# Unread TensorE products in two waits of a four-layer tower kernel, between attention and the expert loop

## The chip, the cores and the metric

One Trainium2 chip, of which the kernel uses one core. The metric is the device time of one execution in microseconds; of several runs the median counts. TensorE is PE in the rows, VectorE DVE, ScalarE ACT, GpSimd POOL, SyncE SP.

## What is computed

2048 tokens of width 64 go through an embedding lookup and four residual layers: a gated state-space (Mamba) block, a tree of small experts chosen by the sign of a score, attention with 8 heads of width 64 and a strict causal mask, and a top-2 mixture of 16 experts with hidden width 128. The change lies between the last two. Cut to that part, the reference reads:

```python
h = h + _L1_attn_ref(_layernorm(h), Wq, bq, Wk, bk, Wv, bv, Wu, bu)
x = _layernorm(h)
gate_logits = x @ gate_w + gate_b                       # 16 logits for each token
topk_vals, topk_idx = jax.lax.top_k(gate_logits, 2)
topk_w = jax.nn.softmax(topk_vals, axis=-1)
hid = jax.nn.relu(jnp.einsum('bsh,ehf->bsef', x, w1) + b1)
expert_out = jnp.einsum('bsef,efh->bseh', hid, w2) + b2
moe = jnp.sum(topk_w[..., None] * take_along_axis(expert_out, topk_idx), axis=2)
y = x + moe
h = h + (y - mean(y)) / jnp.sqrt(var(y) + 1e-5) * gamma + beta
```

## The kernel before

The kernel is written engine by engine. Each engine has one program, executed in order, and the programs meet in named semaphores: an instruction increments one with `then_inc`, and an engine waits with `wait_ge`. There is no planner; the order of each engine is the order in the text.

Tokens lie in 16 tiles of 128 (`NT`), or in 4 chunks of 512 (`NCH`, `BANK` = 512). PSUM is one tensor `ps` of 8 banks of 128 x 512 floats. `ident` is a 128 x 128 identity in fp32, and `xt` holds the transposed tokens, 128 x 2048 in fp32; its rows 0 to 63 are written again by `turned` (L1207).

Attention runs over 32 units (head, chunk). A unit's last steps are a copy of its sums from bank 6 or 5 to `ot` on ScalarE (L1379), eight recorded matmuls of the output projection on TensorE (`project`, L1083), and three small operations on VectorE that add the head to `h3` (`add_head`, L1854 to L1864).

From there to the expert loop the order is a single series:

1. VectorE clears two tiles and normalises `h3` into `xn` (`layernorm`, L1447 to L1462, with one square root on ScalarE at L1202).
2. TensorE transposes the 16 tiles of `xn` into banks 0 to 3 (`turn_tokens(3)`, L783), after `s_xn`.
3. ScalarE copies the four banks into `xt` (`turned(3)`, L1207), and afterwards into `x1` (L1392) for the experts.
4. TensorE multiplies each tile by the gate weights, 16 columns each (L1125), into bank 4, and transposes `b1` (L1127).
5. VectorE finds the two largest logits, forms the gate weights `ge` and their three bf16 parts `g3` (L1904 to L1940), and computes the low parts of `x1` (L1947). It sets `s_g` and `s_xl`.
6. TensorE multiplies `g3` by a bf16 identity and transposes `ge`, for each of the 16 tiles (L1134, L1135).
7. VectorE copies the four banks into `bc` (L1952), and ScalarE four into `gT` (L1401).
8. The expert loop begins: for each of 4 chunks and 16 experts `up` (L1148, L1153) and `down` (L1162), with the biases of a chunk at L1180, while ScalarE, VectorE and GpSimd handle the hidden values. Banks 6 and 7 are written by VectorE in this loop.

An fp32 product is recorded as two matmuls. fp32 transposes are recorded as one each.

Of the kernel before, what the change touches and what calls it, by code (L numbers as in the profile page):

```python
# [32 lines left out]
BANK = 512  # L33
# [18 lines left out]
def tower_kernel(nc, a, out):  # L52
# [35 lines left out]
    with ExitStack() as ctx:  # L88
        def sb(name, shape, dt=F32):
            return ctx.enter_context(nc.sbuf_tensor(name, shape, dt))  # L90
# [4 lines left out]
        ps = ctx.enter_context(nc.psum_tensor("ps", [P, 8, BANK], F32))  # L95
# [52 lines left out]
        ident = sb("ident", [P, P])  # L148
# [20 lines left out]
        xt = sb("xt", [P, T])  # L169
# [309 lines left out]
        UNITS = [(h, ic) for h in range(NH) for ic in range(NCH)]  # L479
        NU = len(UNITS)  # L480
        FIRST = [sum(4 * (ic + 1) for _, ic in UNITS[:n]) for n in range(NU + 1)]
        STEPS = [(n, k) for n, (_, ic) in enumerate(UNITS) for k in range(4 * (ic + 1))]
        NS_ALL, HEAD = len(STEPS), FIRST[NCH]

# [287 lines left out]
        def _(pe):  # L772
# [2 lines left out]

            XN = ((1, 2), (3, 4), (5, 6), (7, 7))

            def turn_tokens(k):

                for c in range(NT):  # L780
                    if c % HT == 0:
                        pe.wait_ge(s_xn, XN[k][c // HT])
                    last = pe.transpose(ps[0:E, c // TPC, (c % TPC) * P:(c % TPC + 1) * P], xn[:, c, :], ident[:, :])  # L783
                    if c % TPC == TPC - 1:
                        last.then_inc(s_xtp, 1)
# [16 lines left out]
            pe.matmul(ps[:, 6, 0:DI], xpw[0:RK, :], dtwT[:, :], start=True, stop=True).then_inc(s_wdp, 1)  # L802

            turn_tokens(0)

            pe.wait_ge(s_wds, 1)
            pe.wait_ge(s_pad, 1)
            for c in range(NCH + 1):
                if c < NCH:
# [5 lines left out]
                    for k in range(2):  # L815
                        pe.matmul(ps[:, b, :], wconv[:, k, :], x2[:, c * BANK + 3 - 2 * k:c * BANK + 3 - 2 * k + BANK],
                                  start=(k == 0), stop=(k == 1))
                    pe.matmul(ps[:, b + 1, :], wz[:, :], x2[:, c * BANK + 3:c * BANK + 3 + BANK], start=True, stop=True)
                    pe.matmul(ps[0:E, b + 2, :], wg[:, :], x2[:, c * BANK + 3:c * BANK + 3 + BANK],
                              start=True, stop=True).then_inc(s_in, 1)  # L820
# [64 lines left out]
            for k in range(2):  # L885
                m = pe.transpose(ps[0:E, 7, k * P:(k + 1) * P], w1n[:, k, :], ident[:, :])
            m.then_inc(s_w1p, 1)
            turn_tokens(1)
            pe.wait_ge(s_w1T, 1)
            for c in range(NT):  # L890
# [90 lines left out]
            for k, w in enumerate((wqk[:, 0, :], wqk[:, 1, :], wv[:, :])):  # L981
                for h in range(NH):
                    m = pe.matmul(ps[0:E, 4 + k, h * E:(h + 1) * E], w[0:E + 1, h * E:(h + 1) * E], vdrop[:, :],
                                  start=True, stop=True)
                m.then_inc(s_vw, 1)
            for k, bank in ((0, 3), (2, 7)):
                pe.wait_ge(s_vwt, 2 if k == 0 else 3)
                for h in range(NH):
                    hs = slice(h * E, (h + 1) * E)
                    m = pe.matmul(ps[0:E, bank, hs], turned_w[:, k, hs], wu[0:E, h, 0:E] if k else turned_w[:, 1, hs],  # L990
                                  start=True, stop=True)
# [126 lines left out]
                    n_projected += 1  # L1118


            turn_tokens(3)
            pe.wait_ge(s_xt, 3 * NCH)
            pe.wait_ge(s_we, N_WE)
            for c in range(NT):
                m = pe.matmul(ps[:, 4, c * NE:(c + 1) * NE], xt[:, c * P:(c + 1) * P], gw[:, :], start=True, stop=True)  # L1125
            m.then_inc(s_lg, 1)
            pe.transpose(ps[:, 5, 0:NE], b1[:, :], ident[0:NE, 0:NE]).then_inc(s_b1p, 1)  # L1127

            pe.wait_ge(s_g, 1)
            pe.wait_ge(s_b1T, 1)  # L1130
# [891 lines left out]
```

## Time and profile before

| | us |
|---|---|
| three runs | 1012.29, 1016.67, 1018.91 |
| median | 1016.67 |
| the profiled execution, its own time | 1018.24 |
| its span | 1016.5 |
| TensorE busy in the span | 794.8 (78%) |
| VectorE busy | 676.0 (67%) |
| GpSimd busy | 635.0 (62%) |
| ScalarE busy | 594.8 (59%) |
| mean granted TensorE clock | 0.895 |

How the rows are read. The chain of work that ended last is followed back from the last instruction, at each step to what released it; a row gives start, duration, engine, tile and line. A timeline row gives start and duration in us, engine, line, operation, output and inputs, partitions, the shape, the count of merged instructions, and in square brackets the idle time before it and what ended it. A row of the windows gives a stretch from start to end, its length, then for PE, its weight loads (PEld), DVE, ACT and POOL the busy time with the number of instructions that began, and at last the granted TensorE clock as a share of full speed (1.00 is 2.4 GHz, 0.50 is 1.2 GHz; a value between is a mean over the stretch), the DMA share and GB/s. Ends of matmuls are modelled: back to back, the starts tell more than the durations. On the page, each digit of section 2 is one fortieth of the span, 25.4 us.

### The profile page before, as it was taken

The numbers are of one execution on the slowest core, as the hardware profiler recorded it, in microseconds if no ns is written. First come the engines' busy times: TensorE is split into PE (matmuls) and PEld (weight loads), VectorE is DVE, ScalarE is ACT, GpSimd is POOL, SyncE is SP. The second block draws the span as 40 slices with busy tenths as digits, with TensorE's granted clock in tenths as the row PEclk, the third lists the DMA queues.
The fourth block names the chain that finished last, engine by engine and source line by source line (L and its number), as shares of the span: only waits on it lengthen the run. The fifth ranks groups of instructions, "written<-read, shape, count | busy, mean of one in ns | idle before, by whom it ended". The sixth has DMA issues, their size and how long they took to land.

```text
span 1016.5 us, 13228 instructions
## 1 busy us (share of the span) xinstructions
PE 794.8 (78%) x3959; PEld 553.5 (54%) x3960; DVE 676.0 (67%) x1251; ACT 594.8 (59%) x1163; POOL 635.0 (62%) x586
## 2 busy tenths in 40 slices
PE   1648888851559990799999999999999999349993
PEld 1212222231559980476767777677777676245662
DVE  5368999968736645576667676666666762557776
ACT  3446666642424422467776777777767678238882
POOL 7105666610766616278888888989888889405662
PEclk9978999976659975699999999999999999659996
DMA  3600000057010000000000000000000000000000
GB/s 26 138 0 1 0 1 1 1 74 117 19 56 17 15 16 16 1 1 1 1 2 1 1 1 2 1 1 1 1 1 2 0 2 1 0 0 1 1 1 21
DMA packets 32154, 13.74 MB, mean 14 GB/s; under 512 B 27154, under 2 KB 30359, under 8 KB 32090
## 3 DMA queue, kind: packets, MB, share of 16 engines
q1 hardware_dynamic: 30554, 11.29, 5.9%
q0 software_dynamic: 1536, 1.67, 1.3%
q8 instruction: 30, 0.49, 0.2%
q14 instruction: 34, 0.28, 0.1%
HBM read 9.52 MB, written 3.44 MB: 13 GB/s over the span
## 4 chain that ended last, share of the span: by engine, by line
PE 55%; POOL 15%; DVE 15%; ACT 7%; issue 5%; DMA 2%; POOLq 0%; SPq 0%; ACTq 0%; DVEq 0%
POOL arena L652 7%; PE ps L1026 7%; PE ps L1052 6%; PE ps L1071 5%; PE ps L955 5%; PE ps L1053 5%; PE ps L1073 5%; ACT late L1275 3%; PE ps L1162 3%; PE ps L1148 3%; PE ps L936 2%; PE ps L1083 2%; POOL plo L728 2%; POOL slots_x L682 2%; DVE mx L1834 1%
## 5 line engine op out<-in xcount | busy, mean ns | idle before, releaser
L728 POOL TENSOR_TENSOR plo<-arena,phi 128x512 fp32r<-128x512 f32 (+1 forms) x320 | 361.8, 1130 | 68.7 <-ACT arena L1373 32.9
L1834 DVE TENSOR_REDUCE mx<-ps 128x1 f32<-128x512 f32 (+2 forms) x320 | 189.0, 608 | 104.0 <-PE ps L1026 57.5
L1372 ACT ACTIVATE phi<-ps 128x512 fp32r<-128x512 f32 (+1 forms) x320 | 173.1, 541 | 124.8 <-PE ps L1053 76.0
L1373 ACT ACTIVATE arena<-ps 128x512 f32<-128x512 f32 (+1 forms) x320 | 172.2, 538 | 0.0
L652 POOL TENSOR_TENSOR arena<-arena,late 128x512 f32<-128x512 f32 x64 | 81.1, 1268 | 97.8 <-DVE arena L1588 66.2
L1052 PE MATMUL ps<-qk 128*128 128x512 f32 (+1 forms) x320 | 126.4, 395 | 1.9 <-DVE qk L1848 1.9
L1071 PE MATMUL ps<-phi,vx 128*128 128x512 f32 (+1 forms) x320 | 125.4, 392 | 0.0
L1026 PE MATMUL ps<-qk 128*128 128x512 f32 (+2 forms) x320 | 122.2, 397 | 1.4 <-DVE qk L1825 1.4
L1073 PE MATMUL ps<-plo,vx 128*128 128x512 f32 (+1 forms) x320 | 118.3, 370 | 2.7 <-POOL plo L728 2.5
L1053 PE MATMUL ps<-qk 128*128 128x512 f32 (+1 forms) x320 | 117.3, 367 | 0.0
L854 PE MATMUL ps<-arena,ident 128*128 128x512 f32 x128 | 72.3, 647 | 21.7 <-POOL arena L652 21.6
L1588 DVE TENSOR_TENSOR_SCAN arena<-ps,arena 128x512 f32<-128x512 f32 x64 | 80.6, 1261 | 0.0
L1073 PEld LDWEIGHTS ps<-plo,vx 128*128 128x128 f32 x320 | 60.8, 190 | 15.8 <-POOL plo L728 7.7
L767 POOL TENSOR_TENSOR qk<-arena,qk 128x512 fp32r<-128x512 f32 x32 | 41.3, 1290 | 44.0 <-ACT qk L1411 42.7
L1052 PEld LDWEIGHTS ps<-qk 128*128 128x128 f32 x320 | 61.8, 193 | 11.8 <-DVE qk L1848 2.3
L1026 PEld LDWEIGHTS ps<-qk 128*128 128x128 f32 x320 | 61.8, 195 | 11.8 <-issue 3.8
L1071 PEld LDWEIGHTS ps<-phi,vx 128*128 128x128 f32 x320 | 62.0, 194 | 8.4
L1053 PEld LDWEIGHTS ps<-qk 128*128 128x128 f32 x320 | 61.0, 190 | 7.6
L1275 ACT ACTIVATE late<-ps 128x512 f32<-128x512 f32 x64 | 38.2, 597 | 43.1 <-POOL arena L652 42.4
L695 POOL TENSOR_TENSOR arena<-arena 128x768 f32 (+1 forms) x32 | 46.4, 1473 | 25.5 <-PE ps L936 21.3
L1162 PE MATMUL ps<-qk 128*128 128x512 f32 x128 | 51.5, 489 | 0.7 <-POOL qk L767 0.7
L1424 ACT ACTIVATE arena<-ps,b1T 128x512 f32<-128x512 f32 x64 | 44.0, 690 | 11.7 <-PE ps L1148 11.7
(354 smaller groups left out, 1561.1 us busy)
## 6 DMA issues: line engine op xcount, KB each, us to landing
w2a_raw<-in_L_ffn_w2s SPq DMA_DIRECT2D x7, 512.0 KB, 9.2
w<-in_L_ffn_w SPq DMA_DIRECT2D x3, 512.0 KB
slots_x<-arena SPq DMA_DIRECT2D x4, 304.0 KB, 3.1
arena<-slots_x SPq DMA_DIRECT2D x1, 912.0 KB, 4.6
w2a_raw<-in_L_ffn_w2s SPq DMA_DIRECT2D x2, 256.0 KB, 6.5
slots_y<-sq SPq DMA_DIRECT2D x4, 128.0 KB, 2.3
slots_y<-xn SPq DMA_DIRECT2D x4, 128.0 KB, 2.4
out_h<-xn SPq DMA_DIRECT2D x1, 512.0 KB, 3.8
```

The source lines that it names most:

```text
L652: pool.tensor_tensor(hc[:, g % 4, :], hs[:, g % DS, :], c_sb[:, g % 2, :], ALU.mult).then_inc(s_hc, 1)
L728: pool.tensor_tensor(plo[:, g % RING, lo:BANK], pt[:, g % RING, lo:BANK], phi[:, g % RING, lo:BANK].bitcast(F32), ALU.subtract).then_inc(s ...
L1026: m = pe.matmul(ps[:, g % 3, 0:w], q1[:, h % 2, q0:q0 + P], k1[:, jc * BANK:jc * BANK + w], start=True, stop=jc < ic)
L1052: pe.matmul(ps[:, bank, lo:BANK], k1[:, k * P:(k + 1) * P], q1[:, h % 2, qs], start=True, stop=False)
L1053: m = pe.matmul(ps[:, bank, lo:BANK], k2[:, k * P:(k + 1) * P], q2[:, h % 2, qs], start=False, stop=k < 4 * ic)
L1071: pe.matmul(ps[:, bank, lo:BANK], vx[:, k, :], phi[:, g % RING, lo:BANK], start=(k == 0), stop=False)
L1073: pe.matmul(ps[:, bank, lo:BANK], vx[:, k, :], plo[:, g % RING, lo:BANK], start=False, stop=last)\
L1162: m = pe.matmul(ps[:, 4 + c % 2, :], w2p[:, w, :, :].rearrange("p k e -> p (k e)"), hp[:, k, w % HR, :], start=False, stop=(w == NE - 1 an ...
L1372: act.activation(phi[:, g % RING, lo:BANK], ps[:, 3 + g % 2, lo:BANK], ACT.Exp)
L1373: act.activation(pt[:, g % RING, lo:BANK], ps[:, 3 + g % 2, lo:BANK], ACT.Exp).then_inc(s_ex, 1)
L1588: dve.tensor_tensor_scan(hs[:, k, :], ps[:, 4 + g % 2, :], dbu[:, g % 2, :], hs[:, k, BANK - 1:BANK] if c else 0.0, ALU.mult, ALU.add).the ...
L1834: dve.tensor_reduce(mx[:, n % 2, r, jc:jc + 1], ps[:, g % 3, 0:w], AX_X, ALU.max).then_inc(s_mxd, 1)
```

## The change

A helper `keep_warm(bank, n)` issues n products of the identity with the first 512 columns of `xt`, in fp32, all into the same PSUM bank, each starting and ending its own accumulation. Nothing reads the result. TensorE's program calls it twice: with 15 products into bank 6 after the last projection of attention and before `turn_tokens(3)`, and with 13 into bank 6 after the transpose of `b1` and before the wait for `s_g`. No semaphore is added or moved, and the other engines' programs are the same.

```diff
--- before.py
+++ after.py
@@ -775,6 +775,11 @@
 
             XN = ((1, 2), (3, 4), (5, 6), (7, 7))
 
+            def keep_warm(bank, n):
+
+                for _ in range(n):
+                    pe.matmul(ps[:, bank, :], ident[:, :], xt[:, 0:BANK], start=True, stop=True)
+
             def turn_tokens(k):
 
                 for c in range(NT):
@@ -1118,6 +1123,8 @@
                     n_projected += 1
 
 
+
+            keep_warm(6, 15)
             turn_tokens(3)
             pe.wait_ge(s_xt, 3 * NCH)
             pe.wait_ge(s_we, N_WE)
@@ -1125,6 +1132,8 @@
                 m = pe.matmul(ps[:, 4, c * NE:(c + 1) * NE], xt[:, c * P:(c + 1) * P], gw[:, :], start=True, stop=True)
             m.then_inc(s_lg, 1)
             pe.transpose(ps[:, 5, 0:NE], b1[:, :], ident[0:NE, 0:NE]).then_inc(s_b1p, 1)
+
+            keep_warm(6, 13)
 
             pe.wait_ge(s_g, 1)
             pe.wait_ge(s_b1T, 1)
```

## Rows read from the trace of the kernel before

**Rows 1.** The page: span, busy engines, granted clock in 40 slices, chain by engine.

```profile
span 1016.5 us, 13228 instructions
...
PE 794.8 (78%) x3959; PEld 553.5 (54%) x3960; DVE 676.0 (67%) x1251; ACT 594.8 (59%) x1163; POOL 635.0 (62%) x586
...
PEclk9978999976659975699999999999999999659996
...
PE 55%; POOL 15%; DVE 15%; ACT 7%; issue 5%; DMA 2%; POOLq 0%; SPq 0%; ACTq 0%; DVEq 0%
```

**Rows 2.** The chain of work that ended last, in order of time, 871 to 923 us.

```profile
871.70 1.98 PE ps L1083 x8
...
891.86 0.60 ACT xt L1207
...
906.90 2.49 DVE qk L1947 x4
...
914.89 0.70 DVE late L1952
...
915.63 0.75 PE ps L1148 x2
...
922.64 0.86 PE ps L1180 x2
```

**Rows 3.** TensorE's timeline between attention and the expert loop.

```profile
888.22 3.60 PE L783 MATMUL ps<-ident,xn 128*64 128x128 f32 x16 [14.55 <-DVEq L1902]
892.50 4.68 PE L1125 MATMUL ps<-gw,xt 128*128 128x16 f32 x32 [0.68 <-ACT xt L1207]
897.11 0.28 PE L1127 MATMUL ps<-ident,b 16*128 16x16 f32 x1
909.52 0.31 PE L1134 MATMUL ps<-identb,arena 128*96 128x128 bf16 x1 [12.13 <-DVE qk L1947]
```

**Rows 4.** One-microsecond windows, 869 to 917 us; after them most of the loop.

```profile
869.00:870.00 1.00, 0.56 (x2) 0.30 (x2) 0.00 (x0) 0.00 (x0) 0.92 (x2) 1.00 0.00 0
...
871.00:872.00 1.00, 0.31 (x3) 0.30 (x2) 0.00 (x0) 0.60 (x1) 0.00 (x0) 0.59 0.00 0
...
891.00:892.00 1.00, 0.82 (x4) 0.35 (x2) 0.00 (x0) 0.73 (x2) 0.00 (x0) 0.67 0.00 0
...
893.00:894.00 1.00, 1.00 (x12) 1.00 (x11) 0.00 (x0) 1.00 (x3) 0.00 (x0) 1.00 0.00 0
...
895.00:896.00 1.00, 1.00 (x8) 1.00 (x7) 0.00 (x0) 0.32 (x1) 0.61 (x1) 0.54 0.00 0
896.00:897.00 1.00, 1.00 (x6) 1.00 (x6) 0.00 (x0) 0.00 (x0) 1.00 (x1) 0.50 0.00 0
...
915.00:916.00 1.00, 0.37 (x2) 0.30 (x2) 0.57 (x1) 0.47 (x1) 0.00 (x0) 0.72 0.00 0
916.00:917.00 1.00, 1.00 (x6) 0.50 (x4) 0.00 (x0) 0.60 (x1) 0.00 (x0) 1.00 0.00 0
...
930.00:1000.00 70.00, 68.60 (x304) 46.18 (x303) 51.30 (x83) 56.96 (x97) 43.99 (x42) 1.00 0.00 1
```

**Rows 5.** TensorE's timeline at 77 us, the start of an earlier stage.

```profile
77.28 0.58 PE L863 MATMUL ps<-late,sel 96*128 96x512 bf16 x1 [10.03 <-DVE arena L1561]
```

**Rows 6.** The one-microsecond window at 86 us.

```profile
86.00:87.00 1.00, 1.00 (x4) 0.32 (x3) 1.00 (x1) 0.45 (x1) 0.00 (x0) 0.94 0.00 0
```

**Rows 7.** TensorE's timeline at 83 us, two fp32 records and the next matmul.

```profile
82.91 1.91 PE L854 MATMUL ps<-arena,ident 128*128 128x512 f32 x2
84.61 0.63 PE L863 MATMUL ps<-late,sel 96*128 96x512 bf16 x1
```

**Rows 8.** TensorE's timeline at 342 us, twelve fp32 transposes and the next matmul.

```profile
342.13 1.52 PE L936 MATMUL ps<-ident,arena 128*128 128x128 f32 x12
343.41 0.64 PE L955 MATMUL ps<-w2a,zr 128*128 x4
```

**Rows 9.** ScalarE's timeline, the four copies into x1.

```profile
892.35 2.03 ACT L1392 ACTIVATE qk<-ps 64x512 fp32r<-64x512 f32 x4
```

## The prediction

> **What bounds the kernel now.** I read the page first, for its span, its engine shares and its slices of time. TensorE is busy 78% of the span, and the chain that ended last runs through it for 55% [rows 1]. The reader should look at the PEclk line: the granted clock is near 9 in most slices and stands at 6 and 5 in slices 35 and 36 of 40, from 864 to 915 us. The second view was the chain in order of time, from the last head of attention to the expert loop [rows 2]. It goes from TensorE's last projection (871.70) over VectorE's sums and layer norm to the token transposes, ScalarE's copies, the gate logits, VectorE's gating, the gate transposes and VectorE's copies of them to the first expert product at 915.63. So in these 44 us everything is in series, and a part that gets shorter moves the end directly, while nothing else waits behind another engine. The third view was TensorE's timeline [rows 3]: idle 14.55 us before the token transposes (888.22) and 12.13 us before the gate transposes (909.52). VectorE fills both. The fourth was the table of one-microsecond windows [rows 4], which gives the granted clock: 1.00 until 871, then half (1.2 of 2.4 GHz) through the first idle time and nearly all token transposes; back at 1.00 late in window 891; down again in window 895, in the middle of the gate logits; half until window 915, the moment at which the expert loop begins. The loop itself runs at 1.00 with TensorE busy 68.60 of 70 us.
>
> The change can therefore only win in three pieces of TensorE work that run at half clock: the token transposes, the second part of the gate logits, and the gate transposes. The loop has nothing to gain. All the rest before 871 is untouched, since the new products stand behind it in TensorE's order.
>
> **Where the clock switches.** A window's mean clock gives the instant. Window 891 reads 0.67, so 0.66 us at half and 0.34 us at full: the rise is at 891.66, 3.4 us after TensorE resumed at 888.22. Window 915 reads 0.72: rise at 915.56, 6.0 us after 909.52. The longest case is elsewhere: TensorE resumed at 77.28 with small gaps and got its clock in window 86 (0.94), 8.8 us later [rows 5, 6]. Down: window 871 reads 0.59, a fall at 871.2, while the last matmuls of attention waited for GpSimd; window 895 reads 0.54, a fall at 895.1, 3.3 us after the last transposes, during matmuls of only 16 columns that are "busy" throughout.
>
> **What one added product costs.** It is an fp32 128x128 by 128x512 product, recorded as two matmuls. The nearest rows have the same form: a pair on the chain takes 0.86 us at full clock (L1180) [rows 2], and at half clock 1.70 us lie from the start of a pair at 82.91 to the next matmul at 84.61 [rows 7]. So n products take 0.86 n, plus half of the time C that passes at half clock. For C the rows give 3.4, 6.0 and 8.8 us; I take 4.5 for each stretch, near the low end, because these products leave no gap between them and the 8.8 us case had some. The products read `ident` and `xt` and write bank 6; the last reader of bank 6 (the copy to `ot` of the last but one unit) is past, and the first writer after is VectorE in the loop. So they add no wait on another engine, no DMA, nothing on SP or GpSimd; what queues behind them is TensorE's own work alone.
>
> **Stretch 1.** TensorE is free at 873.68 (871.70 + 1.98). 15 products: 15 x 0.86 = 12.9, plus 4.5/2 = 2.2, together 15.1 us, against 14.54 us until 888.22. They end 0.6 us late: **+0.6** (C = 3.4: +0.1; 6.0: +1.4; 8.8: +2.8).
>
> **Token transposes and copies.** Now 888.22 to 892.46, 4.24 us. The 16 transposes take 3.60 us at half clock, 0.21 each. Twelve fp32 transposes at full clock took 1.28 us (342.13 to 343.41), 0.107 each [rows 8]. So the first four and their latency need 0.6 us instead of 1.1, and then ScalarE is the limit: four copies of this shape back to back took 2.03 us in the `x1` copies, 0.51 each [rows 9]. 0.6 + 3 x 0.51 + 0.6 = 2.7 us: **-1.5**. The bounds are 0 and -1.5.
>
> **Gate logits (L1125).** Now 4.68 us for 32 matmuls. At full clock 12 stand in a window, at half 6 [rows 4]: 2.8 us if all at full, 5.3 if all at half. Between the last transposes (about 890.5) and the next product lie about 4 us of copies and of 16-column matmuls. The rows show a fall 3.3 us into just this kind of work, so I expect it again, somewhere in or after the logits. I take 4.0 us, the middle of both ends: **-0.7** (-1.9 to +0.6).
>
> **Stretch 2.** VectorE's gating needs 12.3 us from the end of the logits (897.20) to 909.52, and TensorE is free 0.2 us after it begins (L1127). After such a fall 13 products take 13 x 0.86 + 2.2 = 13.4, with the 0.2 us 13.6: **+1.3** (no fall: 11.4, hidden, 0; C = 3.4: +0.8; 6.0: +2.1; 8.8: +3.5).
>
> **Gate transposes and copies.** Now 909.52 to 915.63, 6.1 us. Each of 16 token groups takes 0.32 us at half clock (16 groups in 5.3 us), 0.16 at full. VectorE's first copy can then begin after 0.9 us, and its four copies of 0.70 follow one another; four such operations (L1947) took 2.49 us, 0.62 from start to start [rows 2], and I take 0.65: 0.9 + 3 x 0.65 + 0.7 = 3.6: **-2.5** (0 to -2.5).
>
> **The transposes, rule against row.** Window 891 shows the clock rising when nothing but L783 transposes had run since 888.22, and fp32 transposes at full clock ran in half the time [rows 4, 8]. The Trainium skill, "TensorE: Matmul & The Clock Gate", Part 4 (PE-mode transpose), says that the full clock does not engage for transposes, which do not count as busy in the same way. By that rule the two gains above would be nothing and the sum +1.2 us, by the rows -2.8 us; here the trace contradicts the rule, and it stays as a small rival.
>
> **Sum.** +0.6 - 1.5 - 0.7 + 1.3 - 2.5 = **-2.8 us**. The profiled execution took 1018.24 us (its span 1016.5, 1.7 around it), so it would take 1015.4. It lies 1.6 us above the median of the runs (1016.67); for the median I forecast **1013.9 us**, 0.3% less.
>
> **The rivals.**
> - *The clock stays up between the stretches.* The logits gain 1.9 and the second products are hidden: +0.6 - 1.5 - 1.9 + 0 - 2.5 = -5.3 us, 1011.4. For it: only some 4 us of thin work are left. Against: the fall at 895.1 came after 3.3 us of it.
> - *Late rise, slower than before.* The products keep to half clock so long that they overrun. The place is each stretch's end, the price 0.5 us per us of C in each. The sum changes sign where the mean C is above 4.5 + 2.8 = 7.3 us. With 8.8 in both, and nothing from the logits: +2.8 - 1.5 + 0 + 3.5 - 2.5 = +2.3, 1019.0. For it speaks the 8.8 us row; against it, that TensorE had gaps there. A fall just as the loop begins has a like size: 3.4 us at half in a loop in which TensorE is nearly full costs 1.7 us.
> - *Transposes gain nothing* (they lose or do not use the clock): +0.6 - 0.7 + 1.3 = +1.2, 1017.9.
> - *The change does not do what it says*: unread fp32 products never raise the clock. 15 x 1.70 = 25.5 against 14.54, 11.0 late; 13 x 1.70 + 0.2 = 22.3 against 12.3, 10.0 late; logits +0.6; together +21.6, 1038.3. Against it: the clock rose in window 86 among fp32 pairs and bf16 ones, and in 891 under fp32 transposes.
>
> **How the numbers follow.** Forecast 0.50; clock stays up 0.18; late rise or fall at the loop 0.18; transposes gain nothing 0.07; never raised 0.04; other 0.03. A measurement of this kernel tells about 1% (10 us) from no change, the three runs alone span 6.6 us. All cases but one lie within 6 us of before, so: faster by over 1% 0.04, within 1% 0.91, slower by over 1% 0.05. The range goes from 1009.0 (clock stays up, and some 2 us for the scatter of a median) to 1019.5 (late rise, a little scatter); the forecast's own bounds, with C from 3.4 to 6.0, and the logits from -1.9 to +0.6, are -5.0 to +0.1 us, 1011.7 to 1016.8.
>
> **What the profile of the changed kernel would show.** Windows at 1.00 from about 878 on, and L783 starting 0 to 1.5 us later than 888.22, released by TensorE's own queue and no longer by VectorE. L783 records near 0.27 us, and the 16 in under 2.2 us. L1125 with records of two lengths, or a fall of the clock in or just after it. The idle time before L1134 gone, and 1 to 2 us more than 12.3 between the logits' end and L1134. L1134 to L1148 in about 3.6 us. The expert loop of equal length. It is wrong if the clock stays at half through the products, if the transposes stay at 0.21 us each, or if the loop starts at half clock; a difference of more than 6 us from anywhere outside 871 to 916 us would be something I have not thought of.

## The result and the profile after

| | before | after |
|---|---|---|
| median of 22 runs each, us | 1017.36 | 1013.37 |
| lowest to highest | 1012.29 to 1020.38 | 1008.66 to 1014.74 |
| profiled execution, its own time | 1018.24 | 1013.37 |
| its span | 1016.5 | 1011.6 |
| mean granted TensorE clock | 0.895 | 0.910 |

The ratio is 0.9959, with a 95% interval from 0.9946 to 0.9971: 4.0 us less in the median, where 2.8 us were forecast (1016.67 to 1013.9). It lies inside the range and within the 1% that was called no change.

The page of the changed kernel, its span, busy engines and granted clock in 40 slices, answers to [rows 1]:

```profile
span 1011.6 us, 13340 instructions
...
PE 816.1 (81%) x4015; PEld 560.8 (55%) x4016; DVE 676.4 (67%) x1251; ACT 594.5 (59%) x1163; POOL 635.0 (63%) x586
...
PEclk9978999976659975699999999999999999899996
```

All 40 digits of the clock are those of before except two: the 6 and the 5 of slices 35 and 36 are now 8 and 9. The 56 new TensorE instructions are the 28 products, two recorded each. At this resolution nothing upstream of 871 us and nothing in the loop has changed its clock.

TensorE's timeline of the changed kernel between attention and the loop answers to [rows 3]:

```profile
871.07 1.97 PE L1088 MATMUL ps<-wu,ot 128*128 128x65 f32 x8 [0.69 <-ACT ot L1388]
872.83 15.12 PE L781 MATMUL ps<-xt,ident 128*128 128x512 f32 x30
887.79 1.91 PE L788 MATMUL ps<-ident,xn 128*64 128x128 f32 x16
890.52 3.88 PE L1132 MATMUL ps<-gw,xt 128*128 128x16 f32 x32 [0.82 <-ACT xt L1216]
894.54 12.82 PE L781 MATMUL ps<-xt,ident 128*128 128x512 f32 x26
...
907.21 0.22 PE L1143 MATMUL ps<-identb,arena 128*96 128x128 bf16 x1
...
910.79 0.73 PE L1157 MATMUL ps<-qk 128*128 128x512 f32 x2 [0.78 <-DVE late L1961]
```

The lines have moved: L783 is L788 now, L1125 is L1132, L1134 is L1143, L1148 is L1157, the last projection (L1083) is L1088, and the products are L781. The idle times of 14.55 and 12.13 us are gone; the products stand in them. The 16 token transposes take 1.91 us instead of 3.60.

The one-microsecond windows of the changed kernel, in the columns of [rows 4]:

```profile
870.00:871.00 1.00, 0.38 (x1) 0.19 (x1) 0.00 (x0) 0.58 (x1) 0.00 (x0) 0.54 0.00 0
...
876.00:877.00 1.00, 1.00 (x2) 0.34 (x1) 1.00 (x1) 0.98 (x2) 0.74 (x1) 0.54 0.00 0
...
888.00:889.00 1.00, 1.00 (x12) 1.00 (x11) 0.00 (x0) 0.57 (x2) 0.00 (x0) 1.00 0.00 0
...
893.00:894.00 1.00, 1.00 (x11) 1.00 (x11) 0.00 (x0) 0.34 (x1) 0.58 (x1) 0.99 0.00 0
894.00:895.00 1.00, 1.00 (x5) 0.93 (x5) 0.53 (x3) 0.33 (x2) 1.00 (x1) 0.50 0.00 0
...
897.00:898.00 1.00, 1.00 (x3) 0.45 (x2) 1.00 (x15) 0.00 (x0) 0.00 (x0) 0.80 0.00 0
...
908.00:909.00 1.00, 1.00 (x15) 1.00 (x13) 0.93 (x2) 0.86 (x2) 0.00 (x0) 1.00 0.00 0
```

The clock fell at 870.1 and rose at 876.9, 4.1 us after the products began. It held through the token transposes, fell at 894.0 at the very end of the logits, rose at 897.4 and held through the gate transposes into the loop.

The whole difference is in the 44 us between the last projection and the loop. From the start of the projection (L1083, L1088) to the first `up` there are 43.93 us before and 39.72 after, 4.21 less; the span fell by 4.9, and the rest lies upstream, in code that is the same (the projection begins 0.6 us earlier). VectorE's own work in it is the same in both profiles: its layer norm ends 16.4 us after the projection began, its last `x1` part 12.2 us after the logits' end. The pieces, from the two timelines, in us:

| piece | before | after | measured | forecast |
|---|---|---|---|---|
| projection to token transposes | 16.52 | 16.72 | +0.20 | +0.6 |
| token transposes to logits | 4.28 | 2.73 | -1.55 | -1.5 |
| gate logits | 4.68 | 3.88 | -0.80 | -0.7 |
| logits' end to gate transposes | 12.34 | 12.81 | +0.47 | +1.3 |
| gate transposes to loop | 6.11 | 3.58 | -2.53 | -2.5 |
| sum | 43.93 | 39.72 | -4.21 | -2.8 |

### The profile page after: what moved, and what is told of

It is laid out like the page before. It is cut to its first block, busy times and chain, and to the rows that moved or that the text cites. A ratio compares the mean times of both kernels' runs of the same rounds, so it can differ in the third digit from the quotient of the medians.

```text
span 1011.6 us, 13340 instructions
## 1 busy us (share of the span) xinstructions
PE 816.1 (81%) x4015; PEld 560.8 (55%) x4016; DVE 676.4 (67%) x1251; ACT 594.5 (59%) x1163; POOL 635.0 (63%) x586
## 4 chain that ended last, share of the span: by engine, by line
PE 56%; POOL 14%; DVE 14%; ACT 8%; issue 5%; DMA 1%; POOLq 0%; ACTq 0%; DVEq 0%
POOL arena L652 8%; PE ps L1031 7%; PE ps L1057 6%; PE ps L1076 5%; PE ps L960 5%; PE ps L1058 5%; PE ps L1078 5%; ACT late L1284 3%; PE ps L1171 3%; PE ps L781 3%; PE ps L1157 3%; PE ps L941 2%; PE ps L1088 2%; POOL slots_x L682 2%; POOL plo L728 1%
```

## The experiments

The edits are against the changed kernel, except where "before" is named. "Stretch" is the time from the start of the last projection to the first `up` in the profiled run, 43.93 us before and 39.72 after. It shows where a change lies, which the runs can't, whose times scatter over 6 us for a reason that a later part of this section looks for. It comes from one profiled execution of each kernel, though, and the last row of the table shows that the same code in this stretch can also take 46.27 us. The ratios are estimated from all runs and are not quotients of the medians; the two differ by up to 0.002.

| run | stretch, us | median, us | ratio to before, 95% interval |
|---|---|---|---|
| first block only | 41.75 | 1014.82 | 0.9981, 0.9961 to 1.0 |
| second block only | 42.65 | 1016.18 | 0.9992, 0.9972 to 1.0011 |
| 8 and 7 products | 43.93 | 1014.94 | 0.9995, 0.9974 to 1.0016 |
| 14 and 12 products | 40.40 | 1011.66 | 0.9961, 0.9939 to 0.9982 |
| 30 and 26 products | 63.86 | 1033.08 | 1.0165, 1.0132 to 1.0198 |
| a bridge to the logits | 39.75 | 1013.55 | 0.9966, 0.9945 to 0.9986 |
| 14, 12 and 11 ahead of the tree | 38.96 | 1010.47 | 0.9947, 0.9926 to 0.9968 |
| all five waits | 38.97 | 1007.24 | 0.9914, 0.9895 to 0.9934 |
| all, counts fitted | 39.09 | 1007.69 | 0.9928, 0.9902 to 0.9954 |
| before, with 11 ahead of the tree | 46.27 | 1016.96 | 1.0009, 0.9993 to 1.0025 |

**The first block alone.**

```diff
             keep_warm(6, 15)
             ...
-            keep_warm(6, 13)
```

> Only the 15 products ahead of the token transposes. Theory (the gain is the granted clock in the pieces that follow each block): token transposes and copies in 2.7 us instead of 4.2, logits in about 3.9 instead of 4.7, the start of the transposes 0.3 us late; the gate transposes stay at half clock and take 6.1 us. Together about -2.0 us against before, 1015.4. Rival (the second block carries the whole gain, the first is eaten by its overrun): within 0.5 us of before, 1017.4.

Measured: the stretch is 2.18 us shorter, and the ratio of 0.9981 is 1.9 us. The pieces are as the theory has them: token transposes to logits 2.72, logits 3.75, gate transposes to loop 5.90. Only the start of the transposes came 0.5 us late instead of 0.3. The rival, that the second block does it all, falls by the stretch; the interval of the ratio just reaches 1.0 and could not decide it alone.

**The second block alone.**

```diff
-            keep_warm(6, 15)
             ...
             keep_warm(6, 13)
```

> Only the 13 products ahead of the gate transposes. Theory: token transposes and logits as before (4.2 and 4.7 us), the products begin at half clock and end 0.8 to 2 us after VectorE, the gate transposes and copies in 3.6 us instead of 6.1: -0.5 to -1.7 us, about 1016.2. If the two blocks are independent, this and the run with the first block alone add up to the -4.0 us of both. Rival: the same -2.5 + 0.5 = -2.0 us as in the changed kernel.

TensorE's timeline and two windows of this run:

```profile
896.68 13.60 PE L781 MATMUL ps<-xt,ident 128*128 128x512 f32 x26
...
910.11 0.22 PE L1142 MATMUL ps<-identb,arena 128*96 128x128 bf16 x1
```

```profile
894.00:895.00 1.00, 1.00 (x8) 1.00 (x7) 0.00 (x0) 0.58 (x1) 0.34 (x1) 0.63 0.00 0
...
901.00:902.00 1.00, 1.00 (x4) 0.42 (x3) 0.67 (x5) 0.12 (x1) 0.00 (x0) 0.96 0.00 0
```

The clock fell at 894.3 and rose at 901.1, so that 4.4 us of products ran at half; the block ended 1.2 us later than in before (13.58 against 12.34 from the logits' end), and the gate transposes gained 2.53. The stretch is 1.28 us shorter; the runs (0.8 us, interval on both sides of 1) don't contradict it. The two blocks alone add up to 3.46 us, both together give 4.21: the rest is the overrun of the second block, 1.24 us here and 0.47 in the changed kernel. Its size hangs on how much of it runs at half clock: 4.4 us here, 2.9 in the changed kernel.

**Products that stop early.**

```diff
-            keep_warm(6, 15)
+            keep_warm(6, 8)
             ...
-            keep_warm(6, 13)
+            keep_warm(6, 7)
```

> 8 and 7 products instead of 15 and 13, so that TensorE is idle for about 6 us at the end of each stretch. Theory: the clock is granted during the products and is taken back before VectorE is done, so all three pieces run at half clock again and the time is that of before, 1017.4 within 0.7 us. Rival (the gain comes from a TensorE that has lately worked, not from the clock at the moment of the transposes): most of the -4 us stays, 1013.5.

TensorE's timeline, and two windows, of this run:

```profile
867.66 9.22 PE L781 MATMUL ps<-xt,ident 128*128 128x512 f32 x16
...
882.43 3.46 PE L788 MATMUL ps<-ident,xn 128*64 128x128 f32 x16 [5.55 <-DVEq L1911]
```

```profile
882.00:883.00 1.00, 0.57 (x3) 0.50 (x4) 0.32 (x1) 0.00 (x0) 0.00 (x0) 0.59 0.00 0
...
902.00:903.00 1.00, 0.00 (x0) 0.00 (x0) 1.00 (x3) 0.00 (x0) 0.00 (x0) 0.83 0.00 0
```

The clock had been granted, and was taken back at 882.2, 0.2 us ahead of the token transposes and 5.3 us after the last product, and at 902.7, 1.1 us ahead of the gate transposes and 2.7 us after the last product. The pieces are near those of before (token transposes 3.46 us against 3.60, logits 4.81 against 4.68, gate transposes to loop 6.10 against 6.11), and the stretch is the same, 43.93 us. That TensorE had lately worked is worth nothing here; what counts is the clock at the moment of the work. The ratio of 0.9995 (0.9974 to 1.0016) agrees and excludes the rival's 4 us. The profiled execution itself took 1012.45 us, 5.8 less than that of before, all of it upstream of 866 us; this is what led to the part on the scatter below.

**One product less in each block.**

```diff
-            keep_warm(6, 15)
+            keep_warm(6, 14)
             ...
-            keep_warm(6, 13)
+            keep_warm(6, 12)
```

> One product less in each block. Theory: both blocks of the changed kernel end after VectorE (by about 0.3 and 0.5 us), so with 0.86 us less in each the overrun is gone and the clock stays granted: 0.5 to 0.8 us faster than the changed kernel, about 1012.7, -4.8 us against before. Rival (the blocks end in time and the shift comes from elsewhere): equal to the changed kernel, 1013.4.

TensorE's timeline, and two windows, of this run:

```profile
869.44 14.13 PE L781 MATMUL ps<-xt,ident 128*128 128x512 f32 x28
884.21 1.94 PE L788 MATMUL ps<-ident,xn 128*64 128x128 f32 x16 [0.64 <-DVEq L1911]
886.97 3.98 PE L1132 MATMUL ps<-gw,xt 128*128 128x16 f32 x32 [0.82 <-ACT xt L1216]
891.10 13.56 PE L781 MATMUL ps<-xt,ident 128*128 128x512 f32 x24
```

```profile
890.00:891.00 1.00, 1.00 (x8) 0.96 (x7) 0.01 (x1) 0.00 (x0) 1.00 (x1) 0.66 0.00 0
...
897.00:898.00 1.00, 1.00 (x3) 0.38 (x2) 0.93 (x3) 0.00 (x0) 0.00 (x0) 0.92 0.00 0
```

Half of the expectation held: the first block now ends 0.6 us early (16.53 instead of 16.72 us to the transposes). The second, with a product less, took 13.56 us instead of 12.82, because the clock, down from 890.3, rose only at 897.2: 6.1 us of it at half. So this profile's stretch is 0.7 us longer than the changed kernel's, and the ratio, 0.9961 against 0.9959, is the same. This fall came 0.8 us ahead of the products and that of the changed kernel 0.5 us, yet the time at half clock was 6.1 us against 2.9. The expected 0.5 to 0.8 us of the runs are not shown.

**Twice as many.**

```diff
-            keep_warm(6, 15)
+            keep_warm(6, 30)
             ...
-            keep_warm(6, 13)
+            keep_warm(6, 26)
```

> 30 and 26 products, twice as many. Theory: past the end of VectorE's work each product lies in full on the chain, so the 15 and 13 extra ones cost 15 x 0.86 + 13 x 0.86 = 24.1 us over the changed kernel: 1037.5. Rival (unread products to one bank are dropped or overlap, so that their price is not the recorded one): less than half of it, under 1025.

TensorE's timeline of this run, the ends of the stretch:

```profile
867.08 1.97 PE L1088 MATMUL ps<-wu,ot 128*128 128x65 f32 x8 [0.69 <-ACT ot L1388]
...
930.94 0.77 PE L1157 MATMUL ps<-qk 128*128 128x512 f32 x2 [0.78 <-DVE late L1961]
```

Measured: the stretch is 63.86 us, 24.14 over the changed kernel, for 28 products more: 0.86 us each. Once the products outlast VectorE they are paid in full, at the price of the row on which the forecast went. The two runs stood at 1032.6 and 1033.6 and not at 1037.5. In the profiled one, the slower, this is upstream: the last projection began at 867.1 here and at 871.1 in the changed kernel.

**A bridge between transposes and logits.**

```diff
             turn_tokens(3)
+            for _ in range(4):
+                pe.matmul(ps[:, 6, 0:P], ident[:, :], ident[:, :], start=True, stop=True)
             pe.wait_ge(s_xt, 3 * NCH)
```

> The changed kernel plus four unread products of 128 columns (together as long as one of 512) in the 0.82 us in which TensorE waits for ScalarE's copies, between the token transposes and the gate logits. Theory A: the fall of the clock in the logits is owed to that idle time and goes away: logits in 2.8 instead of 3.9 us and no overrun of the second block, 1.5 us less than the changed kernel. Theory B: it is owed to the 16-column logits themselves and stays: no difference from the changed kernel, 1013.4, within 0.4 us.

TensorE's timeline of this run:

```profile
887.52 1.91 PE L788 MATMUL ps<-ident,xn 128*64 128x128 f32 x16
889.27 1.06 PE L1130 MATMUL ps<-ident 128*128 128x128 f32 x8
890.25 3.86 PE L1134 MATMUL ps<-gw,xt 128*128 128x16 f32 x32
```

The idle 0.82 us are gone and nothing else has changed: the clock fell at 893.7, the logits took 3.86 us, the stretch 39.75. Theory A falls: the fall comes while TensorE is busy throughout, and not from the wait ahead of the logits. That the 16-column matmuls alone bring it, as theory B says, is not shown, since the token transposes stand close ahead of them in every run.

**Where the 5 us between runs come from.** The runs of both kernels stand in two groups. Of the changed kernel's 22 runs four lie from 1008.66 to 1008.99 and 17 from 1012.55 to 1014.74, one between; before's lowest four lie from 1012.29 to 1012.71, one at 1014.91, and 17 from 1016.55 to 1020.38. The two profiles compared so far are both of the upper group, so the group has no part in the 4.2 us. The granted clock of the slices differs between the profiles: 6, 5 in slices 11 and 12 (254 to 305 us) in these two, and 7, 7 in the run with 8 and 7 products, whose 1012.45 us are of the lower group. One-microsecond windows, of before and of that run, at the tree's tile loop, which begins at 289 and 288 us:

```profile
304.00:305.00 1.00, 1.00 (x9) 1.00 (x8) 0.74 (x3) 0.42 (x2) 1.00 (x2) 0.71 0.00 0
```

```profile
295.00:296.00 1.00, 1.00 (x10) 1.00 (x10) 0.68 (x2) 0.28 (x1) 1.00 (x1) 0.95 0.00 0
```

The same loop gets its clock at 304.6 in the one and 295.1 in the other, 15 and 7 us after it began. Of the 5.8 us between these two profiles, 1.5 lie ahead of the loop, 4.0 between its start and the first matmul of attention (L983, L988), and 0.3 in attention. The other profiles without products in the tree divide in the same way: where the clock came at 303 to 305 us (before, the changed kernel, the first block only, the second block only, the bridge) the last projection began at 870.8 to 871.7, and where it came at 295 to 296 us (8 and 7, 14 and 12, and 30 and 26 products) at 865.9 to 867.7. But the 14 and 12 profile, with the early rise, took 1011.00 us, 3 us above the lowest three of its runs, so the loop's clock alone does not make the groups. These differences suggested unread products there too, in the 10 us in which TensorE waits for the scattered tokens:

```diff
+            keep_warm(2, 11)
+
             place = [pe.alloc_register(f"place{i}") for i in range(2 * BT * 2)]
```

on top of the 14 and 12 products:

> 14 and 12 products as in the run with one product less in each, and 11 more into bank 2 in the 10.4 us wait of TensorE ahead of the tree's tile loop (279 to 289 us). The runs of every kernel so far fall into two groups 5 us apart, and their profiles differ in when the clock is granted in that loop: at 304.6 us in the slower ones, at 295 to 296 in the faster ones. Theory: with the clock granted from the first transposes on, both groups become one, at or below the lower group of the 14 and 12 run (1007.5 to 1008.0): 1005 us, with a spread under 2 us. Rival (the two groups come from elsewhere, say the DMA scatter ahead of the loop): two groups 5 us apart stay.

TensorE's timeline of this run:

```profile
278.35 9.66 PE L781 MATMUL ps<-xt,ident 128*128 128x512 f32 x22
288.56 0.87 PE L943 MATMUL ps<-ident,arena 128*128 128x128 f32 x6 [0.56 <-POOL arena L695]
```

```profile
361.00:362.00 1.00, 0.91 (x5) 0.92 (x6) 0.58 (x2) 0.00 (x0) 0.00 (x0) 0.68 0.00 0
```

The clock stayed at 1.00 from the products to 361.4, ahead of the tree's last matmuls, where it fell, and the six runs lie from 1009.00 to 1012.66, without a gap of 4 or 5 us between them. But they are not at 1005; the median is 5.5 us above that, and none is as low as the lower group of the 14 and 12 run (1007.54 to 1008.01, on another chip). To see the tree's block without the others, it alone was put into the kernel before:

> The kernel before, without the two blocks of the change, and with only the 11 products ahead of the tree's tile loop. Theory (the two groups of runs come from when the clock is granted in that loop): the runs form one group near the lower group of before, 1012.3, with none at 1017 and above, -4 us in the median. Rival: the two groups at 1012.5 and 1017.3 stay as they are.

This theory, as stated, fell. The runs are one group indeed (11 of 12 from 1014.91 to 1017.60, one at 1021.05), but the upper one; the median is 1016.96. The profile, of a run of 1017.04 us, tells where the gain went in that execution. TensorE's timelines at the end of the tree, of before and of this run:

```profile
365.49 0.76 PE L955 MATMUL ps<-w2a,zr 128*128 x4 [0.79 <-issue]
...
372.03 3.22 PE L983 MATMUL ps<-vdrop,wqk 65*64 65x64 f32 x28 [1.47 <-DVE xn L1781]
```

```profile
361.00 0.85 PE L962 MATMUL ps<-w2a,zr 128*128 x4 [0.80 <-issue]
...
367.59 3.64 PE L990 MATMUL ps<-vdrop,wqk 65*64 65x64 f32 x32 [1.47 <-DVE xn L1790]
```

(The first of the two views ends inside L983, so that 28 of its 32 records are counted.) The tree is done 4.4 us earlier. That is no more than the profile with 8 and 7 products had without products in the tree: from the start of the loop to attention's first matmul it took 78.7 us, this run 79.1 and before 82.7. To have the clock from the loop's start on, instead of 7 us later, gained 0.7 us up to the tree's last matmuls (72.5 us against 73.2), and these, which ran at half in this run, gave 1.1 us back (5.1 against 4.0). So the expectations, 1005 us among them, counted on more from the loop than the lower group's profile already had. The store of the tree's results then takes 3.81 us on the chain instead of 2.34 (3.22 with 14, 12 and 11), and at the last projection of attention 3.5 us of the gain are left (868.20 against 871.70). Then comes the stretch of this study, without products. Timeline and window of this run:

```profile
884.72 3.62 PE L788 MATMUL ps<-ident,xn 128*64 128x128 f32 x16 [14.55 <-DVEq L1911]
889.02 7.01 PE L1133 MATMUL ps<-gw,xt 128*128 128x16 f32 x32 [0.68 <-ACT xt L1216]
```

```profile
890.00:891.00 1.00, 1.00 (x7) 1.00 (x6) 0.00 (x0) 1.00 (x3) 0.00 (x0) 0.50 0.00 0
```

Here the token transposes, of the same length as in before, did not bring the clock back; the logits ran wholly at half and took 7.01 us instead of 4.68, and the stretch took 46.27. So 2.3 us were given back in another stage, whose code is that of before and which began 3.5 us earlier. That the earlier start is what kept the clock down is an inference from one profile: in the run with 8 and 7 products the stretch began earlier still, at 865.90, and the clock rose during the transposes. In the kernel before, an upstream gain can be lost there; with the two blocks of the change (the run with 14, 12 and 11) the same stretch takes 38.96. What the two blocks are worth hangs on this: 4.2 us in the changed kernel against the one, 7.3 us with 14 and 12 products against the other. Whether the two groups of before come from the tree's clock alone stays open: a share of the loop is shown in the profiles, a single cause is not.

**All five waits.** Two more waits of TensorE precede work at half clock. They are filled on top of the 14, 12 and 11 products:

```diff
+            for _ in range(24):
+                pe.matmul(ps[:, 5, :], sel[:, 0, :], sel[:, 0:4, :], start=True, stop=True)
             pe.wait_ge(s_wt, N_WT)
             ...
             for c in range(NT):
                 if c % HT == 0:
+                    keep_warm(4, 6 if c else 17)
                     pe.wait_ge(s_vh, c // HT + 1)
```

> The run with the products ahead of the tree loop, and the same in the two other waits that precede work at half clock: 24 bf16 products ahead of the tree's token transposes (213 to 220 us), and 17 and 6 fp32 products around the transposes of attention's tokens (380 to 397 and 399 to 406 us). Theory: the transposes and scores of the tree gain 1.8 us, the start of attention, at half clock until 423 us, 4 to 5 us: about 998.5. Rival (these stages are bound by VectorE, GpSimd and DMA, not by TensorE): within 1.5 us of the run without them, 1004.

Measured: 1007.24 us, ratio 0.9914, its six runs within 1.7 us (1006.91 to 1008.60). Against the run without the two waits this is 3.2 us less in the median; the theory stood for some 6 and the rival for at most 1.5, so neither came. The tree's part, 1.8 us, is missing in the profile: the next work after its transposes and scores starts at 238.72 us, against 238.81 without the 24 products. Of the attention part, 4 to 5 us, 1.4 are there (from attention's first matmul to its first scores 39.5 us instead of 40.8), and a window of 12 us shows one reason:

```profile
404.00:416.00 12.00, 9.77 (x29) 5.21 (x29) 7.76 (x17) 3.85 (x8) 2.42 (x4) 0.50 0.00 0
```

The clock held until 403.9 and fell there, between two waits of 2.3 and 1.8 us, so the first scores ran at half again. The last run filled these two waits as well and trimmed three counts. Its edit is against the run before it:

```diff
-            for _ in range(24):
+            for _ in range(14):
             ...
-                    keep_warm(4, 6 if c else 17)
+                    keep_warm(4, 6 if c else 16)
             ...
+            keep_warm(4, 2)
             pe.wait_ge(s_apad, 1)
             ...
             prep(0, 5)
+            keep_warm(4, 2)
             ...
-            keep_warm(6, 12)
+            keep_warm(6, 11)
```

> The run with unread products in all five waits, with the counts fitted to its profile (14 bf16 products instead of 24 ahead of the tree's transposes, where 24 ended 0.5 to 1 us late; 16 instead of 17 and 11 instead of 12), and 2 more products in each of the two waits of about 2 us between attention's token transposes and its first scores. Theory: there the clock fell at about 404 us and the next 13 us ran at half; held up, they are 3 to 4 us shorter: 1003.5. Rival (VectorE's maxima and ScalarE's copies bound that stage): within 1 us of the run before, 1007.2.

```profile
404.00:416.00 12.00, 11.04 (x39) 5.29 (x37) 7.93 (x18) 5.11 (x9) 2.46 (x5) 0.78 0.00 0
```

Measured: 1007.69 us, ratio 0.9928, in the range of the rival. But this window of the run shows that the clock was not held up as the theory wanted: it fell at 402.3, came back at 405.8 and fell again from 412.6 to 416.0. So the run does not show that VectorE and ScalarE bound the stage. Its interval overlaps that of the run before, so neither is shown to be the better one. The version with all five waits, at 0.9914 of before, beats the changed kernel too, which stands at 0.9959; their intervals don't overlap. The interval of this last run reaches 0.9954 and does overlap it.

## Why the prediction came out as it did

The direction and the mechanism held: the clock rises during each block, the transposes behind both run at full clock, and the logits nearly to their end. The loop did not change. The sum fell 1.4 us short of the stretch (-2.8 against -4.21). Point by point:

- **Start of stretch 1, +0.6 forecast, +0.20 measured.** The term was mis-sized by 0.4 us: the time at half clock was 4.1 us and not 4.5, and the products began 0.2 us before the last projection's modelled end. The three profiles with 15 products show +0.20, +0.23 and +0.53, inside the bounds of +0.1 to +1.4.
- **Token transposes and copies, -1.5 against -1.55.** Right, with ScalarE's copies as the limit, as forecast (2.73 against 2.7 us).
- **Gate logits, -0.7 against -0.80.** The sum's term came out, its ends did not. I read 12 and 6 records in a window as rates, but a window counts each record that touches it, and not only those that begin in it, so one that crosses from one window to the next is counted twice. At full clock all through the logits take 3.75 us (the run with the first block alone) and not 2.8, at half all through 7.01 and not 5.3. So the bounds of -1.9 and +0.6 were wrong, by these rows -0.9 and +2.3, and the term was right by luck.
- **Stretch 2, +1.3 against +0.47.** This is the step that missed most: 0.8 of the 1.4 us by which the sum fell short. The products took 12.8 us and not 13.4, because only 2.9 us of them were at half clock. C was bounded at 3.4 from below, by a rise that followed an idle TensorE; here the clock fell 0.5 us before the products and rose 3.4 us after that fall. The second block shows 2.9 us (changed kernel), 4.4 (second block only) and 6.1 (14 and 12); the run with 14, 12 and 11 adds 3.2. So C is no property of the products alone: nearly the same block, begun 0.5 and 0.8 us after a fall, was at half clock for 2.9 and 6.1 us. One profile could not tell it. The forecast of 1 to 2 us more than 12.3 ahead of the gate transposes missed with it.
- **Gate transposes and copies, -2.5 against -2.53.** Right, VectorE's four copies as the limit.

Of the rivals, that the products never raise the clock is excluded by every profile with a block. The late rise, which would have made it slower, did not come in any profile with the blocks; 6.1 us at half clock was the longest. That its price is real the doubled blocks show: 0.86 us for each product past VectorE's end. The clock staying up between the stretches came in no profile with both blocks: it fell in the logits or within 0.5 us of their end in every one. Nearly its gain came all the same: where the clock fell at the very end of the logits (the run with 14, 12 and 11) these took 3.74 us, 12 products were hidden, and the stretch was 38.96 us, 5.0 less than before. That transposes gain nothing is refuted: L788 took 1.91 us at full clock and 3.60 at half. The Trainium skill, "TensorE: Matmul & The Clock Gate", Part 4 (PE-mode transpose), has the full clock not engage for them; in these traces they run at it once it is granted, and window 888, in which TensorE has nothing else, shows it held in the middle of them. Whether the clock comes back while nothing else runs is less sure: it did in before, and in the run with only the tree's block it did not.

## What to carry to other kernels

Where TensorE waits for another engine and then has short work on the chain, read the granted clock of that work in windows of a microsecond: unread products in the wait are worth at most half of what runs at half clock, and less where another engine's copies set the pace (4.28 to 2.73 us and 6.11 to 3.58 here), less what ends the products too late, and each one too many costs its full length. They must reach nearly up to the moment of the work: stopping 5.6 and 3.8 us early left nothing here, while with 0.4 to 1.1 us of idle time behind the last product (the runs with 14 products, and the last run's second block) the clock held. And a kernel whose stages start at half clock can give an upstream gain back downstream by the clock, as one profile here shows, so compare the pieces of the chain, and not only the total, before a change is judged.

## What the runs showed of the hardware

- One kernel's runs on one chip fell into two groups 4 to 5 us apart (with the first block only, four from 1009.8 to 1010.6 and eight from 1014.4 to 1016.1), with nothing in the code to tell them apart; in eight profiles of kernels that are alike up to there the clock of an early loop was granted 7 to 8 or 15 us after its start (before: 304.6, 8 and 7 products: 295.1).
- The clock fell while TensorE was busy throughout: at 893.7, in the last half microsecond of 3.86 us of 16-column matmuls, with a bridge ahead of them.
- After the last dense work the fall came at very different distances: 1.2 us after the end of the tree's products (279.5 to 280.7) in the kernel before, and 5.3 us after the end of the first block (876.9 to 882.2) and 2.7 after that of the second (899.9 to 902.7) in the run with 8 and 7 products.
- 32 recorded fp32 matmuls of 16 columns, each with a weight load of 128 columns, took 3.75 us at full and 7.01 us at half clock. So their length follows TensorE's clock, nearly by the factor of two of wide ones (a pair of 512 columns: 0.86 and 1.70 us).
